# A row-normalised graph layer on one core: first tiles loaded singly, start-up splits reordered, last sum in halves

## The diff under test

Four edits. The first unit of block 0 is loaded as four transfers of one tile (256 KB) in place of one of 1 MB, each with a semaphore of its own, and the first four early products wait for their own tile. ScalarE makes the copies of chunk 12 (the first split chunk) ahead of `leading_h` of group 7, and VectorE makes chunk 12's d and a2 ahead of `trailing_h(7)` and chunk 13's ahead of `cross_h(7)`. GpSimd scales e of groups 5 and 6 only once the last group's shift is there, and e of group 7 after chunk 13's trailing parts. The last block's final sum is made in two halves of 256 columns, stored by SyncE's and by ScalarE's queue.

```diff
+        first_loaded = [sem(f"first_loaded{t}") for t in range(TILES_U - 1)]
...
             def load_unit(i, u):
                 at = u % RING * TILES_U
+                if isinstance(i, int) and i == 0 and u == 0:
+                    for t in range(TILES_U - 1):
+                        sp.dma_start(adj_sb[:, t, :], adj_t[0, 0, :, t, :]).then_inc(first_loaded[t], 16)
+                    sp.dma_start(adj_sb[:, TILES_U - 1, :],
+                                 adj_t[0, 0, :, TILES_U - 1, :]).then_inc(adj_loaded[0], 16)
+                    return
                 sp.dma_start(adj_sb[:, at:at + TILES_U, :], adj_t[i, u]).then_inc(adj_loaded[u % RING], 16)
...
             sp.wait_ge(out_ready, BLOCKS)
-            sp.dma_start(out_t[BLOCKS - 1], out_sb).then_inc(stored, 16)
-            sp.wait_ge(stored, 16 * (BLOCKS + 1))
+            sp.dma_start(out_t[BLOCKS - 1, :, 0:BM // 2], room[:, 2, 0:BM // 2]).then_inc(stored, 16)
+            sp.wait_ge(stored, 16 * (BLOCKS + 2))
...
-            for g in range(GROUPS):
+            for g in range(GROUPS - 1):
+                if g == GROUPS - 3:
+                    pool.wait_ge(scale_ready, GROUPS + 1)
                 scaled_cross_h(g)
-            if FIRST in POOLED:
-                landed(0, FIRST)
-                leading_part(FIRST)
             for c in range(FIRST, CHUNKS):
                 trailing_parts(0, c)
+                if c == FIRST + 1:
+                    scaled_cross_h(GROUPS - 1)
...
                 for k in range(k0, k1):
+                    if k < TILES_U:
+                        pe.wait_ge(first_loaded[k] if k < TILES_U - 1 else adj_loaded[0], 16)
                     pe.wait_ge(h_ready, k + 1)
...
             warm(10)
-            pe.wait_ge(adj_loaded[0], 16)
             early_products(0, TILES_U // 2)
...
                 normalise(g, TILES_G - 2, TILES_G)
+                if g == GROUPS - 1:
+                    act.wait_ge(h_ready, KT)
+                    leading_part(0, FIRST)
                 leading_h(g)
...
-            for c in range(FIRST, CHUNKS):
-                if c == FIRST:
-                    act.wait_ge(h_ready, KT)
+            for c in range(FIRST + 1, CHUNKS):
                 leading_part(0, c)
             with act.Fori(1, BLOCKS) as i:
                 for c in range(CHUNKS):
                     leading_part(i, c)
+            act.wait_ge(out_ready, BLOCKS + 1)
+            act.dma_start(out_t[BLOCKS - 1, :, BM // 2:BM], room[:, 2, BM // 2:BM]).then_inc(stored, 16)
...
+            def add_small_half(half):
+                if half == 0:
+                    dve.wait_ge(large_taken, BLOCKS)
+                    dve.wait_ge(a2_used, chunk(BLOCKS, 0))
+                    dve.wait_ge(stored, BLOCKS * 16)
+                at = slice(half * BM // 2, (half + 1) * BM // 2)
+                nc.vector.scalar_tensor_tensor(room[:, 2, at], small[:, at], HALF + 1.0, room[:, 0, at],
+                                               ALU.mult, ALU.add).then_inc(out_ready, 1)
...
+            trailing_parts(0, FIRST)
             trailing_h(GROUPS - 1)
+            trailing_parts(0, FIRST + 1)
             cross_h(GROUPS - 1)
-            for c in range(FIRST, CHUNKS):
+            for c in range(FIRST + 2, CHUNKS):
                 trailing_parts(0, c)
...
             add_last()
-            add_small(BLOCKS)
+            for half in range(2):
+                add_small_half(half)
```

More of the change, by code:

```diff
@@ L436, in leading_h, with leading_part @@
                                      scale=BELOW / HALF).then_inc(h1_ready, 1)
+            def leading_part(i, c):
+                n = chunk(i, c)
+                u0, u1 = first_tile(c) // TILES_U, (first_tile(c) + WIDE - 1) // TILES_U
+                act.wait_ge(adj_loaded[u0 % RING], unit_landed(i, u0))
+                if u1 > u0:
+                    act.wait_ge(adj_loaded[u1 % RING], unit_landed(i, u1))
+                if reused(i, c):
+                    act.wait_ge(a2_dve, n - SLOTS + 1)
+                nc.scalar.activation(lead_of(c), adj_of(c), ACT.Copy, scale=BELOW).then_inc(lead_ready, 1)
+                if reused(i, c, PARTS):
+                    act.wait_ge(a1_used, n - PARTS + 1)
+                    act.wait_ge(a2_pool, n - PARTS + 1)
+                t0 = 2 if c in POOLED else 0
+                nc.scalar.activation(a1_sb[:, c % PARTS, t0:WIDE, :], adj_of(c, t0), ACT.Copy,
+                                     scale=BELOW).then_inc(a1_ready, 1)
             deviation(0, 0, BT)
@@ L453, in _ @@
                 normalise(g, TILES_G - 2, TILES_G)
+                if g == GROUPS - 1:
+                    act.wait_ge(h_ready, KT)
+                    leading_part(0, FIRST)
                 leading_h(g)
-            def leading_part(i, c):
-                n = chunk(i, c)
-                u0, u1 = first_tile(c) // TILES_U, (first_tile(c) + WIDE - 1) // TILES_U
-                act.wait_ge(adj_loaded[u0 % RING], unit_landed(i, u0))
-                if u1 > u0:
-                    act.wait_ge(adj_loaded[u1 % RING], unit_landed(i, u1))
-                if reused(i, c):
-                    act.wait_ge(a2_dve, n - SLOTS + 1)
-                nc.scalar.activation(lead_of(c), adj_of(c), ACT.Copy, scale=BELOW).then_inc(lead_ready, 1)
-                if reused(i, c, PARTS):
-                    act.wait_ge(a1_used, n - PARTS + 1)
-                    act.wait_ge(a2_pool, n - PARTS + 1)
-                t0 = 2 if c in POOLED else 0
-                nc.scalar.activation(a1_sb[:, c % PARTS, t0:WIDE, :], adj_of(c, t0), ACT.Copy,
-                                     scale=BELOW).then_inc(a1_ready, 1)
-            for c in range(FIRST, CHUNKS):
-                if c == FIRST:
-                    act.wait_ge(h_ready, KT)
+            for c in range(FIRST + 1, CHUNKS):
                 leading_part(0, c)
```

## The program it belongs to

```python
def _layernorm(x, axis=-1, eps=1e-05):
    m = jnp.mean(x, axis=axis, keepdims=True)
    v = jnp.var(x, axis=axis, keepdims=True)
    return (x - m) / jnp.sqrt(v + eps)

def reference(x, adj, L0_gnn_h):          # x, h: 8192x128; adj: 8192x8192; f32
    h = jnp.maximum(_layernorm(x, axis=-1), 0.0)
    return x + (1.0 - 0.1) * (adj @ h) + 0.1 * L0_gnn_h
```

## Baseline

| what | value |
|---|---|
| time, median of 3 runs (lowest, highest) | 760.48 us (760.48, 760.71) |
| time of the profiled execution, its span | 760.67 us, 758.9 us |
| granted TensorE clock, mean | 0.999 |
| PE busy (share of the span) | 752.5 us (99%) |
| DVE, ACT, POOL busy | 736.0 us (97%), 729.5 us (96%), 682.8 us (90%) |
| chain that ended last, by engine | PE 98%, DMA 1%, the rest under 1% each |
| one unit of adj, from issue to landing (median) | 7.2 us |
| one store of 256 KB, from issue to landing (median) | 7.1 us |

### Profiler output for the unedited kernel

How to read it: one execution, slowest core, us unless ns; L and a number is a source line. 1 busy time by engine, 2 the same in 40 slices (tenths; PEclk the granted TensorE clock), 3 DMA queues, 4 the chain that set the end, 5 groups by cost and what they waited for, 6 DMA issues and landing times.

```text
span 758.9 us, 11614 instructions
## 1 busy us (share of the span) xinstructions
PE 752.5 (99%) x2968; PEld 552.0 (73%) x2968; DVE 736.0 (97%) x764; ACT 729.5 (96%) x634; POOL 682.8 (90%) x382
## 2 busy tenths in 40 slices
PE   8999999999999999999999999999999999999998
PEld 5547777777777777777777777777777777777776
DVE  5989999999999999999999999999999999999998
ACT  3899999999999999999999999999999999999995
POOL 0149999999999999999999999999999999999996
PEclk9999999999999999999999999999999999999999
DMA  8999999999999999999999999999999999999990
GB/s 355 419 420 421 345 418 354 399 389 361 418 344 423 369 380 400 340 423 354 396 413 348 399 351 422 374 371 407 344 424 355 406 391 353 419 341 409 395 365 25
DMA packets 45225, 285.33 MB, mean 376 GB/s; under 512 B 5152, under 2 KB 5152, under 8 KB 12448
## 3 DMA queue, kind: packets, MB, share of 16 engines
q1 hardware_dynamic: 45072, 285.23, 95.2%
q10 hardware_dynamic: 144, 0.00, 0.0%
HBM read 281.02 MB, written 4.19 MB: 376 GB/s over the span
## 4 chain that ended last, share of the span: by engine, by line
PE 98%; DMA 1%; SPq 0%; DVE 0%; issue 0%; DVEq 0%
PE large L354 25%; PE small L373 25%; PE small L364 25%; PE large L347 17%; PE large L338 4%; DMA room<-x_t 1%; PE lead L330 1%; SPq L220 0%; DVE room L563 0%; SPq L216 0%; SPq L238 0%; SPq L237 0%; DVEq L562 0%
## 5 line engine op out<-in xcount | busy, mean ns | idle before, releaser
L299 POOL TENSOR_TENSOR a_sb<-adj_sb,a_sb 128x1024 fp32r<-128x1024 f32 (+1 forms) x276 | 575.9, 2102 | 20.2 <-PE small L373 12.3
L580 DVE SCALAR_TENSOR_TENSOR d_sb<-lead,adj_sb 128x1536 fp32r<-128x1536 f32 x276 | 483.9, 1753 | 3.7 <-ACT lead L465 3.7
L465 ACT ACTIVATE lead<-adj_sb 128x1536 fp32r<-128x1536 f32 x276 | 396.6, 1437 | 4.6 <-DVE a_sb L588 4.5
L470 ACT ACTIVATE a_sb<-adj_sb 128x1536 fp32r<-128x1536 f32 (+1 forms) x276 | 341.9, 1239 | 0.0
L354 PE MATMUL large<-d_sb,e_sb 128*128 128x512 f32 x828 | 298.0, 468 | 0.0
L373 PE MATMUL small<-a_sb,h_sb 128*128 128x512 f32 x828 | 234.3, 391 | 0.0
L364 PE MATMUL small<-a_sb,h_sb 128*128 128x512 f32 x828 | 234.0, 391 | 0.0
L588 DVE TENSOR_TENSOR a_sb<-adj_sb,lead 128x512 fp32r<-128x512 f32 (+1 forms) x276 | 228.1, 826 | 0.0
L354 PEld LDWEIGHTS large<-d_sb,e_sb 128*128 128x128 f32 x828 | 155.6, 188 | 96.7 <-issue 74.1
L373 PEld LDWEIGHTS small<-a_sb,h_sb 128*128 128x128 f32 x828 | 155.4, 188 | 34.7 <-issue 0.4
L364 PEld LDWEIGHTS small<-a_sb,h_sb 128*128 128x128 f32 x828 | 155.4, 188 | 34.6
(11 more groups left out here) (31 smaller groups left out, 89.4 us busy)
## 6 DMA issues: line engine op xcount, KB each, us to landing
adj_sb<-adj_t SPq DMA_DIRECT2D x256, 1024.0 KB, 7.2
room<-x_t SPq DMA_DIRECT2D x18, 256.0 KB, 7.4
room<-h_t SPq DMA_DIRECT2D x16, 256.0 KB, 6.4
out_t<-room SPq DMA_DIRECT2D x16, 256.0 KB, 7.1
room<-x_t SPq DMA_DIRECT2D x7, 512.0 KB, 13.4
touch<-adj_t ACTq DMA_DIRECT2D x1, 2.0 KB, 3.2
```

The source lines that it names most:

```text
L299: nc.gpsimd.tensor_tensor(a2_sb[:, c % SLOTS, t0:WIDE, :], adj_of(c, t0), a1_sb[:, c % PARTS, t0:WIDE, :].bitcast(F32), ALU.subtract).then ...
L465: nc.scalar.activation(lead_of(c), adj_of(c), ACT.Copy, scale=BELOW).then_inc(lead_ready, 1)
L470: nc.scalar.activation(a1_sb[:, c % PARTS, t0:WIDE, :], adj_of(c, t0), ACT.Copy, scale=BELOW).then_inc(a1_ready, 1)
L580: nc.vector.scalar_tensor_tensor(d_sb[:, c % SLOTS, 0:WIDE, :], lead_of(c).bitcast(F32), 1.0 + 1.0 / HALF, adj_of(c), ALU.mult, ALU.subtra ...
```

## Measured

The edit hardly moved the run time (+0.21%).

The changed kernel takes 762.00 us in the median of 11 runs (761.35 to 762.66), the kernel before 760.53 us beside it; the ratio is 1.0021, with a 95% interval from 1.0012 to 1.0031. It is slower by about 1.5 us. The profiled execution took 761.69 us with a span of 759.9 us, 1.0 us above those of before, at a granted clock of 1.0.

The account below looks back on a forecast made before the run. The prediction took gapless TensorE work from 14.45 us, started by the landing of x of group 2, as the bound. It summed +0.2 (loads) - 0.2 (copies) - 0.2 us (tail) to about 760.3 us, range 759.3 to 761.0 us.

Parts of the forecast that it names:

- the reordered split of the last group: Start-up: displaced e, h1 and h2 of group 7, first used three chunks later, should just be there; no cost counted.
- 0.7 us of slack: Start-up: moving GpSimd's scaling of e of group 5 away from group 7's square gives VectorE and ScalarE that much.
- one wait of TensorE in the start-up: First trailing products take 0.91 us where others take 0.70; copies made earlier return about 0.2 us.
- The loads by tiles: First unit of block 0: removes the 0.93 us wait before the first early product, then spent waiting for x of group 2.
- The extra time of up to 0.5 us: Start-up loads: three more issues and shorter rows could bring x of group 2 later, 0 to +0.5 us.
- The tail: Kernel's end: 0.69 us sum becomes two of about 0.4 us, second store half as large; 0.1 to 0.2 us less.
- x of group 2 a microsecond earlier: Start-up: small transfers fall differently onto DMA engines; with 0.4 us above, about 758.9 us; chance of over 0.2% faster 0.12.

## Review

### Why the prediction was wrong

**What failed.** The prediction said 760.3 us and called the reordered split of the last group free: the displaced e, h1 and h2 of group 7 "are first used three chunks later and should just be there", with 0.7 us of slack beside. It counted when each result is needed, took every operation to be as long in its new place as in its old one, and looked for one wait of TensorE in the start-up where there were two. The measured time was 762.0 us, against 760.53 us for the kernel before. The main cause is that two VectorE operations were moved into the time of GpSimd's subtractions and grew there by 1.86 us together: h2 of group 7 from 1.09 to 2.50 us, e of group 7 from 1.08 to 1.53 us (both are parts of h that VectorE makes from h1 and the unsplit h, which lie in SBUF). VectorE came late by most of that to the start of block 1, where TensorE waits for it, and TensorE entered the block 1.23 us late. With the new order of the splits alone put into the kernel before, it took 762.27 us for 760.39; with that order alone taken out of the changed kernel, 760.24 us; with the order kept and GpSimd's two subtractions left out, 760.34 us.

**The mechanism.** In the traces a VectorE operation that reads both operands from SBUF does not go on while a GpSimd operation that began earlier runs: h2 ended 0.94 us after the subtraction of chunk 12, and 0.95 us after a subtraction put beside it in the kernel before, nearly the 1.09 us that it takes alone. The d and the a2 of a chunk (the parts of adj that VectorE makes) read one operand from PSUM (`lead`), and do not slow down: d and a2 of chunk 13 took 1.74 and 0.67 us beside the second subtraction; beside an idle GpSimd, with the subtractions left out, those of chunk 12 took 1.76 and 0.68 us. The Trainium skill, page "SBUF — State Buffer", sections "SBUF: two separate sides" and "Who interferes with whom", states this rule: a VectorE instruction with two SBUF inputs contends with a GpSimd instruction that reads SBUF, whichever starts first holds the shared ports for the whole instruction, and the other fully blocks. These traces agree, with the 0.94 and 0.95 us above.

**The sign was in the trace of the kernel before.** The prediction even used it in one direction: it said that a small operation of VectorE (the square of group 7) took 0.89 us beside GpSimd's scaling of e of group 5, and that moving this scaling would free some 0.7 us. That was right (the square took 0.17 us, the last shift came 0.71 us earlier). But the scaling, moved, met the next operation with two SBUF operands, h2 of group 6:

```profile
43.52 0.17 DVE L532 TENSOR_TENSOR square<-rough 128x8 f32<-128x8 f32 x1
...
44.56 1.69 DVE L557 SCALAR_TENSOR_TENSOR h_sb<-h_sb,early_h 128x896 fp32r<-128x896 f32 x1 [0.27 <-ACT h_sb L444]
```

It took 1.69 us where 1.08 stood, and ended 0.94 us after the scaling (44.37 + 0.94 = 45.31 us); that cost nothing, since VectorE waited 1.58 us for ScalarE soon after. The prediction did not ask in the other direction which VectorE operations the reorder puts beside GpSimd. The last block's sums showed the price, in the timeline of the kernel before:

```profile
752.33 1.29 POOL L299 TENSOR_TENSOR a_sb<-adj_sb,a_sb 128x512 fp32r<-128x512 f32 x1
752.37 1.80 DVE L568 SCALAR_TENSOR_TENSOR room<-room 128x512 f32<-128x512 f32 x1
```

An operation of the same kind and size that reads one operand from PSUM ran at the start of block 1, beside the second of three subtractions of GpSimd (66.87 to 69.27 us):

```profile
65.61 6.23 POOL L299 TENSOR_TENSOR a_sb<-adj_sb,a_sb 128x512 fp32r<-128x512 f32 x3
```

```profile
67.70 0.68 DVE L556 SCALAR_TENSOR_TENSOR room<-room,large 128x512 f32<-128x512 f32 x1
```

With both operands in SBUF it took 1.80 us beside GpSimd, with one in PSUM 0.68 us.

**Why VectorE's lateness reached the end.** The prediction named TensorE as the only limit in the start-up, since the chain of waits showed only TensorE, and counted one wait there, 0.91 us for 0.70 at the first trailing products. But VectorE works nearly without a pause there, and at the start of block 1 TensorE must wait until VectorE has taken the sum of block 0. In the kernel before that second wait was already there: the first plain product of block 1 took 1.05 us in the chain where others take 0.86, and it took 0.86 us too in the run with the new order taken out again, where VectorE took that sum 0.8 us earlier (66.90 for 67.70 us). A VectorE 1.39 us late at chunk 14 was 1.31 us late at the first d of block 1 (67.35 for 66.04 us), and TensorE entered block 1 at 69.82 us for 68.59, 0.13 us after VectorE had taken the sum.

**What was right.** The loads by tiles gained nothing, as forecast: the first early product started 0.83 us earlier (8.59 for 9.42 us), and TensorE then waited for x of group 2, which landed at 14.40 us in both profiles. The extra time of up to 0.5 us that was feared there did not show; with these loads x of group 2 landed at 14.03 to 14.40 us in three profiles, without them at 14.19 to 14.42. The wait ahead of the first trailing products did go (0.91 to 0.68 us). The prediction gave that to the copies made earlier, but two of the edits each suffice for it: it goes with the new order of the splits alone (0.69 us, from 54.64 to 55.33 us), and as well with the copies back in their old place and only GpSimd's scaling later (0.70 us). The tail, forecast to shrink by 0.1 to 0.2 us, shrank by 0.3: from the last product to the end of the span are 3.0 to 3.1 us in the three profiles with the sum in halves, 3.3 us in the three without. One sum of the prediction was off: with x of group 2 a microsecond earlier and 0.4 us of other gains the time would be 760.48 - 1.4 = 759.1 us, not 758.9.

**What stays open.** The profiled executions differ by 1.0 us, the medians by 1.5. The rest is of the size by which the landing of x of group 2 scatters between profiles (0.4 us), but no run tells whether it is that. Nor do the times show the gains that the profiles show: with the new order of the splits taken out and the other edits kept, the waits of TensorE and the tail are 0.7 us shorter in the profile, and the kernel took 760.24 us for 760.39, a ratio of 1.0001 (0.9992 to 1.0010).

### What to carry to other kernels

Before an operation is moved on one of VectorE and GpSimd, look what the other will be doing at the new time: in these traces an operation that reads two SBUF operands pays the rest of a GpSimd instruction that is already running, one that reads PSUM does not. A chain that shows only one engine says nothing of how little slack the next engine has; here a wait of 0.2 us at a block's edge was the place where VectorE's delay of 1.31 us passed on as 1.23 us. Work that must be early belongs into the time in which the other engine of the pair is idle, as h2 and e of the last group did before the change.

### What the runs showed of the hardware

A VectorE operation that is held up by GpSimd does not look idle: it is recorded as one long operation (2.50 us for 1.09) with no idle time ahead of it, so the waits in the profile do not name GpSimd for it. It is found by comparing the length of one operation with its fellows of the same shape. It works both ways: GpSimd's copy for chunk 14, begun while VectorE's e of group 7 was running, took 1.77 us where it took 1.05 before.

```profile
56.45 1.77 POOL L295 TENSOR_SCALAR a_sb<-adj_sb 128x1024 fp32r<-128x1024 f32 x1
```

And a GpSimd subtraction whose two operands were the same data took 1.89 us, in the one run that has it, where the same shape with two different tensors takes 2.4 us.
